# Layer 0 of a four-part network: pair products ahead of the decays, dt from fp32 values, and four overwritten products ahead of three waits

## The diff under test

- The pair products (C by B) are done ahead of the decays, on TensorE and ScalarE, and change banks with them; the transposes of B come with them one step earlier. The decays and the state weights move from step 4a to 4b.
- dt comes from the fp32 xn_t and an fp32 copy of its weights, loaded by an 11th transfer: 8 fp32 products of 8 columns in place of 24 split ones. Six split products of the first convolution block stand between them.
- keep_running issues four 128x512 products into a bank whose content the next product overwrites. It stands ahead of the transposes of xhat, of the pair products and of the last output of each sequence.

```diff
@@ banks of the front stage
-... ["dt"] + [f"conv{m}" for m in conv_order] + ["decays", "cb"])
+... ["dt"] + [f"conv{m}" for m in conv_order] + ["cb", "decays"])
@@ loads
+        sp.dma_start(w_dt, dram["w_in"].rearrange("(k p) n -> p k n", p=P)[:, :, INNER + CONV:]).then_inc(ready, 16)
@@ ScalarE
+            def last_silu():
+                silu(4)
+                ps = front.read(act, s, "cb")
+                front.drain(nc.scalar.copy(gm.rearrange("p j l -> p (j l)"), ps[:]), "cb")
             def decays_out():
-                silu(4)
                 ps = front.read(act, s, "decays")
                 front.drain(nc.scalar.activation(ex..., ps[:, 0:3 * TILES * HEADS], ACT.Exp), "decays")
-                ps = front.read(act, s, "cb")
-                front.drain(nc.scalar.copy(gm.rearrange("p j l -> p (j l)"), ps[:]), "cb")
-                    ... "4a": decays_out, "4c": first_chunk}
+                    ... "4a": last_silu, "4b": decays_out, "4c": first_chunk}
@@ VectorE
-                    ... "4a": state_weights, "4c": first_multiply}
+                    ... "4b": state_weights, "4c": first_multiply}
@@ TensorE
+        def keep_running(ps):
+            for i in range(4):
+                mm(ps[:], ident_r, spread(below, 1, 4), start=True, stop=True)
@@ norm_in
                     if k == 0:
+                        if not first(s, 0):
+                            keep_running(ps)
                         pe.wait_ge(xhat_ready.sem, xhat_ready.upto(s))
@@ dt_in
-                pe.wait_ge(xn_split.sem, xn_split.upto(s))
+                for k in range(KD):
+                    front.taken(pe, s, f"xn{k}")
                 ps = front.open(pe, s, "dt")
-                for j in range(TILES):
-                    ins = split_product(ps[:, j * HEADS:(j + 1) * HEADS], [xn_hi, xn_lo of the tile], [w_hi, w_lo of dt])
-                front.fill(ins, "dt")
-                conv_in(0)
+                conv = front.open(pe, s, f"conv{conv_order[0]}")
+                pairs = conv_pairs(conv_order[0])
+                for j in range(TILES):
+                    for k in range(KD):
+                        ins = mm(ps[:, j * HEADS:(j + 1) * HEADS], xn_t[:, k, j * P:(j + 1) * P], w_dt[:, k],
+                                 start=(k == 0), stop=(k == KD - 1))
+                    if j + 1 == TILES:
+                        front.fill(ins, "dt")
+                    if j == 0:
+                        pe.wait_ge(xn_split.sem, xn_split.upto(s))
+                    else:
+                        for i in range(2 * j - 2, 2 * j):
+                            ins = mm(conv[:], *pairs[i], start=(i == 0), stop=(i + 1 == len(pairs)))
+                front.fill(ins, f"conv{conv_order[0]}")
@@ pairs_in, first_chunk
                 ps = front.open(pe, s, "cb")
+                keep_running(ps)
                 pe.wait_ge(c_moved[s.par], s.half * 16 + 16)
                 ...
+                ps = ssd.open(pe, s, "b_tok")       # and the four transposes, out of first_chunk
-                    ... "4a": decays_in, "4b": pairs_in, "4c": first_chunk}
+                    ... "4a": pairs_in, "4b": decays_in, "4c": first_chunk}
@@ output of a chunk
                 ps = ssd.open(pe, s, f"out{j}")
+                if j == TILES - 1:
+                    keep_running(ps)
                 ssd.taken(pe, s, f"yg{j}")
```

More of the change, by code:

```diff
@@ L55 @@
 NO_TOKEN = float(SEQS * SEQ * 16)
-L0_COLS, L0_SPLIT_COLS, L1_COLS = 29824, 13600, 43200
+L0_COLS, L0_SPLIT_COLS, L1_COLS = 29840, 13600, 43200
 LN_EPS = 1e-5
@@ L246, in layer0 @@
     w_b = cut.take(D)
+    w_dt = cut.take(KD, HEADS)
     spare = cut.take(1)
@@ L325, in layer0 @@
     conv_order = [CONV_BLOCKS - 1] + list(range(XS_BLOCKS))
-    front = banks("front", bank[0:2], [f"xn{k}" for k in range(KD)] + ["dt"] + [f"conv{m}" for m in conv_order] + ["decays", "cb"])
+    front = banks("front", bank[0:2], [f"xn{k}" for k in range(KD)] + ["dt"] + [f"conv{m}" for m in conv_order] + ["cb", "decays"])
     ssd_uses = ["b_tok", "xs0", "z0"]
@@ L368, in layer0 @@
     block = ctx.enter_context(nc.Block())
-    LOADS = 10
+    LOADS = 11
     STEPS = ["start"] + [f"{j}{part}" for j in range(TILES) for part in "ab"] + ["4a", "4b", "4c", "4d"]
@@ L618, in front_stage @@
             return {"1a": norm_out, "1b": lambda: first_tap(0), "2a": dt_exp, "2b": lambda: silus(0, 2, 2),
-                    "3a": run_out, "3b": lambda: silus(2, 4, 4), "4a": decays_out, "4c": first_chunk}
+                    "3a": run_out, "3b": lambda: silus(2, 4, 4), "4a": last_silu, "4b": decays_out, "4c": first_chunk}
         def ssd_stage(s):
@@ L808, in front_stage @@
             return {"start": norm, "0b": normed, "1a": split, "1b": dt_in, "2a": lambda: other_taps(1), "2b": dt_out, "3a": run_rest,
-                    "3b": lambda: other_taps(4), "4a": state_weights, "4c": first_multiply}
+                    "3b": lambda: other_taps(4), "4b": state_weights, "4c": first_multiply}
         def ssd_stage(s):
@@ L973, in norm_in, with conv_pairs @@
                     pe.wait_ge(w_split, 4)
+            def conv_pairs(m):
+                c = slice(INNER + m * P, INNER + (m + 1) * P)
+                return [(a, b) for k in range(KD)
+                        for a, b in ((w_hi[:, k, c], xn_hi[:, s.par, k]), (w_hi[:, k, c], xn_lo[:, s.par, k]),
+                                     (w_lo[:, k, c], xn_hi[:, s.par, k]))]
             def conv_in(n):
@@ L977, in conv_in @@
                 ps = front.open(pe, s, f"conv{m}")
-                c = slice(INNER + m * P, INNER + (m + 1) * P)
-                ins = split_product(ps[:], [(w_hi[:, k, c], w_lo[:, k, c]) for k in range(KD)],
-                                    [(xn_hi[:, s.par, k], xn_lo[:, s.par, k]) for k in range(KD)])
+                pairs = conv_pairs(m)
+                for i, (a, b) in enumerate(pairs):
+                    ins = mm(ps[:], a, b, start=(i == 0), stop=(i + 1 == len(pairs)))
                 front.fill(ins, f"conv{m}")
             def dt_in():
-                pe.wait_ge(xn_split.sem, xn_split.upto(s))
+                for k in range(KD):
+                    front.taken(pe, s, f"xn{k}")
                 ps = front.open(pe, s, "dt")
-                c = slice(INNER + CONV, PROJ)
+                conv = front.open(pe, s, f"conv{conv_order[0]}")
+                pairs = conv_pairs(conv_order[0])
                 for j in range(TILES):
[L988 to L991, removed]
-                front.fill(ins, "dt")
-                conv_in(0)
+                    for k in range(KD):
[9 more added lines that the diff above has]
+                front.fill(ins, f"conv{conv_order[0]}")
             def decays_in():
@@ L1019, in pairs_in @@
                 front.fill(ins, "cb")
-            def first_chunk():
                 ps = ssd.open(pe, s, "b_tok")
@@ L1025, in first_chunk @@
                 ssd.fill(ins, "b_tok")
+            def first_chunk():
                 pe.wait_ge(xbc_ready.sem, xbc_ready.upto(s))
@@ L1031, in front_stage @@
             return {"1a": norm_in, "1b": dt_in, "2a": lambda: conv_in(1), "2b": lambda: conv_in(2), "3a": rows_in,
-                    "3b": lambda: conv_in(4), "4a": decays_in, "4b": pairs_in, "4c": first_chunk}
+                    "3b": lambda: conv_in(4), "4a": pairs_in, "4b": decays_in, "4c": first_chunk}
         def ssd_stage(s):
```

## What the kernel has to compute

```python
x = L0_attn_x                                     # (8, 512, 256)
x = _layernorm(x + _L0_attn_ref(x, ...))          # the part that the change touches
x = _layernorm(x + _L0_ffn_ref(x, ...))           # 8 low-rank experts, top 2
x = _layernorm(x + _L1_attn_ref(x, ...))
x = _layernorm(x + _L1_ffn_ref(x, ...))

# _L0_attn_ref
xn = (x - mu) * rsqrt(var + LN_EPS) * ln_w + ln_b
zxbcdt = xn @ in_proj_w.T                         # z 512, xBC 640, dt 8 columns
xBC = silu(depthwise_conv(xBC, 4 taps) + conv_b)  # xs 512, B 64, C 64
dt = softplus(dt + dt_bias)
y = ssd(xs * dt, dt * A, B, C) + D_skip * xs      # decays are exp of cumulative sums of dt * A
yg = y * silu(z); yg = yg * rsqrt(mean(yg ** 2) + eps) * norm_w
return x + yg @ out_proj_w.T
```

## Where the time went without the edit

| what | value |
|---|---|
| median of 3 runs | 1239.4 us |
| profiled execution, its time | 1238.62 us |
| its span | 1236.8 us |
| TensorE busy | 1009.9 us (82%) |
| VectorE busy | 817.2 us (66%) |
| ScalarE busy | 546.4 us (44%) |
| GpSimd busy | 521.9 us (42%) |
| mean granted TensorE clock | 0.888 of full speed |

### Its profile

How to read it: one execution, slowest core, us unless ns; L and a number is a source line. 1 busy time by engine, 2 the same in 40 slices (tenths; PEclk the granted TensorE clock), 3 DMA queues, 4 the chain that set the end, 5 groups by cost and what they waited for, 6 DMA issues and landing times. The chain is left out here.

```text
span 1236.8 us, 17717 instructions
## 1 busy us (share of the span) xinstructions
PE 1009.9 (82%) x5184; PEld 788.6 (64%) x5185; DVE 817.2 (66%) x1852; ACT 546.4 (44%) x775; POOL 521.9 (42%) x490
## 2 busy tenths in 40 slices
PE   2788897989889797989627788887637999999996
PEld 2556675767667575766513344444536889999996
DVE  3556687775868778586448999999842445554554
ACT  2444445354444535445126556554214344444441
POOL 2142626243262635337125767888730222222222
PEclk9778998997889899899758889888667999999998
DMA  6100000000000000000061000000025611111110
GB/s 231 23 1 14 1 14 1 5 11 0 14 0 14 1 5 10 0 14 1 0 214 64 1 1 18 17 17 17 31 73 195 223 48 34 34 34 41 33 34 5
DMA packets 31012, 46.16 MB, mean 37 GB/s; under 512 B 4653, under 2 KB 24750, under 8 KB 30704
## 3 DMA queue, kind: packets, MB, share of 16 engines
q1 hardware_dynamic: 21360, 31.47, 8.7%
q10 hardware_dynamic: 6192, 5.68, 1.9%
q0 software_dynamic: 3408, 8.43, 1.9%
HBM read 34.38 MB, written 11.05 MB: 37 GB/s over the span
## 5 line engine op out<-in xcount | busy, mean ns | idle before, releaser
L933 PE MATMUL l_bank<-l_split 128*128 128x512 f32 (+1 forms) x624 | 151.5, 387 | 10.3 <-DVE l_split L789 7.0
L2057 PE MATMUL moe_hidden<-l_buffers,xres 128*128 128x128 f32 x1248 | 148.6, 278 | 0.6 <-ACT xres L1988 0.6
L2057 PEld LDWEIGHTS moe_hidden<-l_buffers,xres 128*128 128x128 f32 x1248 | 145.2, 195 | 1.0 <-ACT xres L1988 1.0
L2066 PE MATMUL moe_out<-l_buffers 128*128 x624 | 141.0, 379 | 0.0
L933 PEld LDWEIGHTS l_bank<-l_split 128*128 128x128 f32 x624 | 112.0, 208 | 39.4 <-issue 15.4
L2066 PEld LDWEIGHTS moe_out<-l_buffers 128*128 128x128 f32 x624 | 115.6, 190 | 14.2
L1756 PE MATMUL l_bank<-l_buffers 128*128 128x512 f32 x192 | 102.7, 686 | 23.0 <-DVE l_buffers L1570 11.5
L742 DVE SCALAR_TENSOR_TENSOR l_buffers<-l_bank,l_buffers 128x511 f32<-128x511 f32 (+2 forms) x120 | 89.0, 748 | 37.0 <-ACT l_buffers L577 34.2
L1994 ACT ACTIVATE l_buffers<-l_buffers 128x1024 f32<-128x1024 f32 x39 | 41.2, 1057 | 159.2 <-DVE l_buffers L2012 159.2
L1958 POOL TENSOR_TENSOR l_buffers<-l_buffers 128x1 f32<-128x1 f32 x39 | 22.2, 570 | 186.8 <-DVE l_buffers L2028 186.8
L1046 PE MATMUL l_bank<-l_buffers 128*128 128x256 f32 x256 | 76.8, 452 | 18.4 <-ACT l_buffers L624 14.1
(11 more groups left out here) (263 smaller groups left out, 2192.2 us busy)
## 6 DMA issues: line engine op xcount, KB each, us to landing
l_buffers<-in_w SPq DMA_DIRECT2D x16, 1024.0 KB, 6.2
l_buffers<-slots ACTq DMA_DIRECT2D x39, 129.0 KB, 2.2
xres<-in_x SPq DMA_DIRECT2D x1, 3584.0 KB, 17.0
l_buffers<-in_w_in SPq DMA_DIRECT2D x1, 1160.0 KB, 8.1
l_buffers<-in_tables SPq DMA_DIRECT2D x1, 1032.0 KB, 6.5
l_buffers<-l_buffers SPq DMA_DIRECT2D x8, 128.0 KB, 2.2
l_split<-l_own_hi SPq DMA_DIRECT2D x8, 128.0 KB
l_split<-l_own_lo SPq DMA_DIRECT2D x8, 128.0 KB
```

Source lines behind the costliest of these rows:

```text
L933: ins = mm(ps, a, b, start=(i == 0), stop=(i + 1 == len(pairs)))
L2057: ins = mm(hidden_t[s.par][:, f * P:(f + 1) * P], w1_now[:, s.par, k * FF + f * P:k * FF + (f + 1) * P], x_t[:, s.par, k], start=(k == 0), ...
L2066: ins = mm(outs[s.par][:, 0:D], h_t[:, s.par, f], weights[:, bass.ds(e * EXPERT_COLS + (KD * FF + f * D), D)], start=(f == 0), stop=(f == ...
```

## On the chip

Faster: a run takes 3.1% less time than it did.

The changed kernel took 1202.33 us (median of 4 runs, 1197.54 to 1202.83) against 1239.98 us (median of 4 runs) before: a ratio of 0.9687, interval 0.9662 to 0.9713, 37.7 us less. In the profiled executions (span 1236.8 us before, 1200.7 us after) layer 0's last product ended at 623.3 us before and at 580.2 us after, 43.1 us earlier. Layer 1, whose code is the same, took 613.5 us before and 620.5 us after.

A forecast was written before the change was run, and what follows sets the result against it. TensorE was taken to bound layer 0; 1.4 + 2 + 1.4 + 0.75 - 0.5 = 5 us a sequence, 40 us for eight, less a quarter for waits on VectorE: 30 us, so 1209 us, range 1191 to 1227 us.

The forecast's parts named there:

- Products of dt: In dt: 24 narrow products, 2.7 us a sequence, become eight fp32 products of 1.3 us, so 1.4 us go.
- Clock behind dt: Behind dt TensorE ran about 8.5 us at clock 0.50; up to about 4 us a sequence to gain, 2 counted.
- Wide ones between them: In dt: with fewer narrow products and wide ones between, part of the stretch behind should stay at 2.4 GHz.
- The last output of a sequence: At the last output product: new order saves 1.4 us of wait, overwritten products half of 1.5 us of clock, 0.75 us.
- Overwritten products: About 0.25 us each; in waits ahead of xhat's transposes and the output, partly paid ahead of the pair products, 0.5 us.
- A quarter off the sum of 40 us: VectorE, busy 18.6 of 20 us in some slices, makes TensorE wait for its taps more often: 40 us becomes 30.
- The rival ending of 1248 us: Clock falls anyway, VectorE's taps set the pace, overwritten products add 3 us a sequence; slower by over 0.2%: chance 0.06.
- both of the places that were named: Where the forecast saw TensorE's clock lost: the stretch behind dt and the last output product.

## Afterwards

### Why the prediction was right, and which of its terms were not

**The main cause of the 37.7 us is TensorE's clock in layer 0.** Over six sequences the granted clock rose from 0.89 to 0.96 and the time fell from 422.7 to 390.0 us. The 256 rows of output products, unchanged in work, took 63.3 us in place of 76.8 us. Products that do work fell from 367.6 us to an estimated 330 us, of which some 5 us are the cheaper dt. Waits do not explain it: counted together with the overwritten products that fill them, they went from 55.1 us to about 60 us, and without the overwritten products the idle time was 57.6 us. The forecast, 1209 us with a range of 1191 to 1227, rested on the clock and on a shorter wait, and the median of 1202.33 us lies inside. It was pieced together from terms of which several had the wrong size.

**Products of dt, forecast 1.4 us a sequence: measured 0.8.** The step that failed priced eight fp32 products at one row each. The profile has 16 rows for them: 13.8 us for seven sequences, 2.0 us each, against 2.7 us of the 24 split products.

**Clock behind dt, forecast 2 us: measured 1.2 in the stretch itself.** Behind the 24 split products, the stretch with the experts' gate products and the segment sums took 8.4 us at 0.50 in two sequences of six and 4.5 to 4.9 us in the rest; the forecast had taken one such sequence as typical. After the change all are at 1.00, and seven stretches (the seventh without dt ahead) sum to 30.10 us in place of 38.56 us. The fp32 products do this by themselves: with them alone added to the kernel before, six of six stretches ran at 1.00, and layer 0 ended at 597.9 us in place of 623.3 us. Taking them out of the changed kernel moved its end from 580.2 to 604.4 us, the largest single effect. They do it nearly always: over the five kernels with fp32 dt 28 of 30 stretches ran at 1.00 (the other two at 0.72), over the three with split dt 5 of 18. By the time of six sequences the new dt was worth 16.9 us added alone (405.8 us against 422.7) and 18.6 us taken out (408.6 against 390.0), about 3 us a sequence, where the forecast had 1.4 and 2, 3.4 us: the total was nearly right, its split was not.

**"Wide ones between them", given as a part of the reason for the clock behind dt: not needed and not enough.** With six wide products between the split ones the stretch still fell below full clock in four of six sequences (ratio to before 0.9961); fp32 products in one piece held it in six of six (0.9884). Whether it is the shorter narrow time, 2.0 us in place of 2.7, the kind of product, or that the fp32 products start before the split operands are ready, no run tells apart.

**The last output of a sequence, forecast 1.4 us of wait and 0.75 us of clock: measured 1.0 and 1.7.** The waits for the copy were 14.1 us over eight sequences. With the new order and no overwritten products 6.2 us are left, so the order took away 1.0 us a sequence; the overwritten products fill the rest. The seven outputs took 25.3 us in sum before, all of them at or near half clock, and 13.3 us after. Both the order and the overwritten products keep the clock there (each beside the new dt): with the order and no overwritten products five of seven ran at 1.99 us, with the overwritten products in the old order five of seven too; with neither, none did. At this place the parts overlap.

**A wait that the forecast had no term for: 10.1 us over seven sequences, 1.4 us each.** In the old order TensorE waited ahead of the pair products until VectorE had read the last convolution block, whose bank they take: 10.1 us before, 9.9 us with only the old order put back into the changed kernel. Moved ahead of the decays they take the other bank, and the wait is gone; ahead of the decays' own products it is 3.0 us without and 0.2 us with the overwritten products. As the idle time as a whole did not shrink, most of this came back in other waits.

**The shares do not add up.** Taking out the overwritten products, the fp32 dt or the new order delayed the end of layer 0 by 18.1, 24.2 and 13.8 us, 56 us together, where the whole change gained 43.1 us. Parts that only replaced one another would sum to less than the whole. So they also help one another, or part of the 13 us is scatter of single executions; that stays open.

**Overwritten products, forecast as a cost of 0.5 us: they earn their place.** TensorE runs them for about 0.29 us each, 3.5 us a sequence, mostly in waits: idle time was 57.6 us without them and 38.9 us with them. The four ahead of the pair products, forecast as partly paid at 0.5 us, take some 1.2 us where no wait was left; 0.4 us of that comes out of the wait ahead of the decays' products. Without them the changed kernel took 1217.14 us (0.9826 of before, against 0.9687 with them), at a loop clock of 0.93 in place of 0.96, with TensorE just as long busy (349.8 us against 351.1 us). The forecast gave them no gain beyond the last output; more came elsewhere: the first of the six sequences ran at 0.84 in 67.7 us before and at 1.00 in 54.4 us after, and without the overwritten products at 0.88 in 61.3 us.

**A quarter off the sum of 40 us, for longer waits on VectorE: only part of it in layer 0.** Some waits did grow, as expected: for VectorE's scaling of the product with the carried state from 4.3 to 6.9 us, for the residual ahead of the next products of z from none to 5.9 us, for the input of the segment sums (dt times A) from 6.9 to 8.4 us. But layer 0 gained 43.1 us, more than the 40 us that the forecast had before it took off the quarter. The nearness of the forecast is partly luck: layer 1's mixer took 300.7 us after and 293.4 us before with the same code, which takes 7 us off. In the six experiments it took between 293.6 and 300.6 us without a pattern that follows the change, so what sets it is open.

On the clock, the Trainium skill, "TensorE: Matmul & The Clock Gate", section "What's actually happening", says that the half rate is the default state and that activity releases it. The rows that bear on this are the six sequences at 0.96 with overwritten products, which compute nothing of use, and at 0.93 without; the trace agrees. The same section's table ties the fall to idleness. Here the clock also fell at 295 us of the kernel before, with TensorE recorded as busy from 285 us on, just after 24 narrow products; the measurement decides. Up to the first of the experts' gate products, in columns as in the tables of stretches:

```profile
285.00:290.00 5.00, 5.00 (x27) 3.38 (x26) 3.68 (x6) 2.41 (x5) 2.28 (x4) 1.00 0.00 0
291.60:296.46 4.86, 4.86 (x32) 4.34 (x31) 0.48 (x3) 0.60 (x1) 0.12 (x1) 0.85 0.00 0
```

The rival ending of 1248 us, in which the clock falls in the same places anyway and the overwritten products are only paid for, did not occur: both of the places that were named ran at full clock.

### What to carry to other kernels

Where a stretch of unchanged work takes twice its usual time, look at the granted clock before looking for a wait, and then at what TensorE did just ahead of it: here it was a wait of 2 us ahead of the last output, and 24 narrow products, in one piece or with wide ones between, behind which the clock fell. Few fp32 products can beat many split ones for an output of 8 columns, 2.0 us against 2.7 us here, and hold the clock besides. Put overwritten products where TensorE waits anyway, count fp32 products in rows of the trace and not of the source, and judge each part by taking it out of the finished kernel as well as by adding it alone: two parts can mend the same dip, and here the shares did not sum to the whole. Where the order of uses sets which bank a product takes, a new order also moves waits for banks, so list them before and after.

### What the runs showed of the hardware

- TensorE's clock fell to 1.2 GHz while the engine was recorded as fully busy: 24 split products of 8 columns were followed by 8.4 us at 0.50 and 0.51 in two of six sequences of the kernel before, and by 7.7 to 8.4 us at 0.50 to 0.56 in three of six with that dt in the changed kernel.
- An fp32 product shows as two rows, a split (fp32r) product as one; at full clock 16 fp32 rows of 8 columns took 1.85 us.
- ScalarE's switch from silu to the exponential cost a table load of 1.28 us each time. The Trainium skill, "ScalarE activation tables: per-element evaluation and per-set limits", section "What a function is on this engine", gives 1283 ns between functions of different sets; the trace agrees.
